# Softplus in four quadratic factors for four tiles at once, and expert weights counted by the sync queue, in a state-space mixer with a mixture of experts

## The edit

The polynomial is replaced by a product of four quadratics with complex roots, each written as a square plus a constant: log1p(u) = u * prod over f of ((a_f u + b_f)^2 + c_f). ACT makes the four squares of a whole group (256 columns, `softplus_squares`), DVE multiplies them up in four operations and adds the max in a fifth (`SP_OPS` is 5). The product with A stays as it was (two tiles at a time, function `rates`). All five operations stand in the `mid` of the first tile of the group before, one behind each of the first five levels; `rates` stand at the last level of the odd tiles. In the first stage one operation is done per conv step. POOL sets four more one-column constants at its start. SP takes over the counting of the weights: experts 0 to 3 ahead of its wait for the stored rows, experts 4 to 7 between their loads and the first `load_x`.

```diff
-LOG1P_DEGREE = 9
+LOG1P_DEGREE = 8
+FACTORS = LOG1P_DEGREE // 2
...
-        SPW, SPP = part(2 * HEADS), part(2 * HEADS)
...
+        SPP = part(GT * HEADS)
+        SPQ = part(FACTORS * GT * HEADS).rearrange("p (f c) -> p f c", f=FACTORS)
+        SPB = part(FACTORS)
...
+            def count_expert(e):
+                sp.wait_ge(expert_loaded[e], 3 * 16)
+                sp.sem_inc(experts_in, 1)
+
+            for e in range(EARLY):
+                count_expert(e)
             for par in range(2):
                 sp.wait_ge(o_stored[par], 16 * (TILES // 2))
             for e in range(EARLY, EXPERTS):
                 load_expert(e)
+            for e in range(EARLY, EXPERTS):
+                count_expert(e)
+
             def load_x(k, slot):
...
-            for e in range(EXPERTS):
-                pool.wait_ge(expert_loaded[e], 3 * 16)
-                pool.sem_inc(experts_in, 1)
-
...
+            def softplus_squares(g):
+
+                if g > 0:
+                    act.wait_ge(sp_chain, (g - 1) * SP_OPS + FACTORS)
+                for f in range(FACTORS):
+                    ins = nc.scalar.activation(SPQ[:, f, :], heads_of(DA, g * GT, GT), ACT.Square,
+                                               scale=FACTOR[f][0], bias=SPB[:, f:f + 1])
+                ins.then_inc(spq_made, 1)
...
                     nc.scalar.activation(ETS[par], bank[:, 2 * P:3 * P], ACT.Identity,
                                          bias=DPART[:, 0:1]).then_inc(a_moved, 1)
+                    if t % GT == 0 and t + GT < TILES:
+                        softplus_squares(t // GT + 1)
...
             nc.scalar.activation(DA[:, :], DA[:, :], ACT.Exp, scale=-1.0).then_inc(u_ready, 1)
+            act.wait_ge(u_ready, 1)
+            act.wait_ge(spb_made, 1)
+            softplus_squares(0)
...
-            def softplus(t, k):
+            def softplus(g, k):
+                dt, u = heads_of(DT, g * GT, GT), heads_of(DA, g * GT, GT)
                 if k == 0:
...
+                    dve.wait_ge(spq_made, g + 1)
+                else:
+                    dve.wait_ge(sp_chain, g * SP_OPS + k)
+                if k < FACTORS:
+                    ins = nc.vector.scalar_tensor_tensor(out=SPP, in0=SPQ[:, k, :], scalar=FACTOR[k][2],
+                                                         in1=u if k == 0 else SPP, op0=ALU.add, op1=ALU.mult)
+                else:
                     ins = nc.vector.scalar_tensor_tensor(out=dt, in0=dt, scalar=0.0, in1=SPP, op0=ALU.max, op1=ALU.add)
...
+                ins.then_inc(sp_chain, 1)
+            def rates(n):
...
+                dve.wait_ge(sp_chain, (n // 2 + 1) * SP_OPS)
+                tt(DAR[n % 2], heads_of(DT, 2 * n, 2).rearrange("p (c h) -> p c h", c=2).unsqueeze(2).to_broadcast(twice),
+                   EA[:, :].unsqueeze(1).unsqueeze(1).to_broadcast(twice), ALU.mult).then_inc(da_ready, 1)
...
+                if n < SP_OPS:
+                    softplus(0, n)
+                elif n < SP_OPS + 2:
+                    rates(n - SP_OPS)
...
-                        if first_of < TILES:
-                            for k in between[lev - 1]:
-                                softplus(first_of, k)
+                        later = t // GT + 1
+                        if later < GROUPS:
+                            if t % GT == 0 and lev <= SP_OPS:
+                                softplus(later, lev - 1)
+                            if t % 2 == 1 and lev == LEVELS - 1:
+                                rates(2 * later + t % GT // 2)
```

More of the change, by code:

```diff
@@ L88, in constant_matrices, with log1p_factors @@
     return np.stack([m.astype(np.float32) for m in mats], axis=1)
-def log1p_coefficients():
+def log1p_factors():
     cheb = np.polynomial.chebyshev.Chebyshev.interpolate(
         lambda u: np.log1p(u) / u, LOG1P_DEGREE, domain=[0, 1])
-    power = cheb.convert(kind=np.polynomial.Polynomial, domain=[-1, 1], window=[-1, 1])
-    return [float(c) for c in power(np.polynomial.Polynomial([0.5, 1.0])).coef]
+    lead = cheb.convert(kind=np.polynomial.Polynomial, domain=[0, 1], window=[0, 1]).coef[-1]
+    roots = [r for r in cheb.roots() if r.imag > 0]
+    assert len(roots) == FACTORS and lead > 0
+    return [(s ** 0.5, -s ** 0.5 * r.real, s * r.imag ** 2)
+            for r, s in zip(roots, [lead] + [1.0] * (FACTORS - 1))]
 BLOCKS = HB + XB
@@ L148, in mixer_moe_kernel @@
     A_P1 = 3 * GROUPS
-    COEF = log1p_coefficients()
+    FACTOR = [tuple(float(v) for v in f) for f in log1p_factors()]
     x_dram = x_in.rearrange("(t p) d -> p t d", p=P)
@@ L289, in mixer_moe_kernel @@
         a_written, a_moved, d_written, d_moved = sems("a_written a_moved d_written d_moved")
-        dve_chain, sp_chain = sems("dve_chain sp_chain")
+        dve_chain, sp_chain, spq_made, spb_made = sems("dve_chain sp_chain spq_made spb_made")
         x_loaded = [sem(f"x_loaded{g}") for g in range(GROUPS)]
@@ L316, in mixer_moe_kernel @@
         block = ctx.enter_context(nc.Block())
+        SP_OPS = FACTORS + 1
         def ident():
@@ L450, in _ @@
             nc.gpsimd.memset(MHALF[:, :], -0.5)
+            for f in range(FACTORS):
+                ins = nc.gpsimd.memset(SPB[:, f:f + 1], FACTOR[f][1])
+            ins.then_inc(spb_made, 1)
             nc.gpsimd.iota(IOTA.bitcast(I32), pattern=[[1, EXPERTS]], base=-EXPERTS,
@@ L1091, in _ @@
-            SOFTPLUS = LOG1P_DEGREE + 4
+                    dve.wait_ge(spq_made, g + 1)
[5 more added lines that the diff above has]
+                else:
+                    ins = nc.vector.scalar_tensor_tensor(out=dt, in0=dt, scalar=0.0, in1=SPP, op0=ALU.max, op1=ALU.add)
@@ L1093, in first_softplus @@
+                ins.then_inc(sp_chain, 1)
+            def rates(n):
+                twice = [P, 2, 2, HEADS]
+                dve.wait_ge(sp_chain, (n // 2 + 1) * SP_OPS)
+                tt(DAR[n % 2], heads_of(DT, 2 * n, 2).rearrange("p (c h) -> p c h", c=2).unsqueeze(2).to_broadcast(twice),
+                   EA[:, :].unsqueeze(1).unsqueeze(1).to_broadcast(twice), ALU.mult).then_inc(da_ready, 1)
             def first_softplus(n):
                 if n == 0:
-                    dve.wait_ge(u_ready, 1)
@@ L1097, in first_softplus @@
                     dve.wait_ge(ea_ready, 2)
-                for k in range(FIRST_SP * n, min(FIRST_SP * (n + 1), 2 * SOFTPLUS)):
-                    softplus(k // SOFTPLUS * 2, k % SOFTPLUS)
-            FIRST_SP = 4
+                if n < SP_OPS:
+                    softplus(0, n)
+                elif n < SP_OPS + 2:
+                    rates(n - SP_OPS)
             def carry(q):
@@ L1223, in add @@
                             dve.wait_ge(y_chain, t * Y_TILE + (lev + 1) // 2 + 1)
-                    first_of = t + 4 - t % 2
-                    half = (SOFTPLUS + 1) // 2
-                    todo = range(half) if t % 2 == 0 else range(half, SOFTPLUS)
-                    between = [todo[j:j + 1] if j < LEVELS - 2 else todo[j:] for j in range(LEVELS - 1)]
                     P_TILE, Y_TILE = LEVELS + 1, (LEVELS + 1) // 2
```

21 lines of the change are left out of this document (removed).

## What the kernel has to compute

```
xn = layernorm(x)
proj = xn @ in_proj_w.T                       # gate 512 | xBC 768 | dt 64
xBC = silu(causal_conv4(xBC) + conv_b)        # x 512 | B 128 | C 128
dt = softplus(dt + dt_bias)                   # 64 heads
A = -exp(A_log)
y = ssd(x * dt, dt * A, B, C) + D * x         # heads of 8, state of 128
s = rmsnorm(y * silu(gate)) * norm_w @ out_proj_w.T
e = argmax(sigmoid(xn @ router_w)), p = its probability
f = ((silu(xn @ gate_w[e]) * (xn @ up_w[e])) @ down_w[e]) * p
out = x + s * silu(f)
```

## Baseline

| what | value |
|---|---|
| median of 3 runs | 546.95 us (546.5 to 547.79) |
| the profiled execution, its own time | 545.88 us |
| its span, first to last instruction | 544.1 us |
| mean granted PE clock, share of full | 0.916 |
| busy: PE, DVE, ACT, POOL | 465.5, 398.3, 177.0, 288.1 us |
| mixer, about 80 to 380 us of the span; experts, about 380 to 531 us | |

### Profiler output for the unedited kernel

One profiled execution on the slowest core, in us unless ns is written; L12 is line 12 of the kernel. 1 busy time (PEld: TensorE's weight loads), 2 busy tenths in 40 slices (PEclk: granted clock), 3 DMA queues, 4 the chain that ended last, 5 costly groups with the idle time before them and its releaser, 6 DMA issues. The chain is left out here.

```text
span 544.1 us, 7366 instructions
## 1 busy us (share of the span) xinstructions
PE 465.5 (86%) x2270; PEld 338.3 (62%) x2271; DVE 398.3 (73%) x880; ACT 177.0 (33%) x385; POOL 288.1 (53%) x263
## 2 busy tenths in 40 slices
PE   1786677779998999988889999998959999999970
PEld 1772235566877777956576788997426665665650
DVE  5307898999999999998999999996205544544550
ACT  2541632332333323322323323221323434434420
POOL 3100749583678566586265598991025444444440
PEclk9999677987999979999779999987888999999995
DMA  8994210000000000000000000194863232232224
GB/s 273 295 169 53 104 52 1 1 1 11 9 3 11 10 1 10 11 10 11 1 1 11 11 10 12 39 343 155 311 217 106 87 103 81 88 106 78 68 59 173
DMA packets 27176, 42.10 MB, mean 77 GB/s; under 512 B 2980, under 2 KB 19880, under 8 KB 26952
## 3 DMA queue, kind: packets, MB, share of 16 engines
q1 hardware_dynamic: 23432, 30.53, 19.3%
q0 software_dynamic: 3712, 11.17, 6.9%
HBM read 31.42 MB, written 14.47 MB: 84 GB/s over the span
## 5 line engine op out<-in xcount | busy, mean ns | idle before, releaser
L494 POOL TENSOR_TENSOR ARENA<-ARENA 128x512 f32<-128x512 f32 x112 | 143.1, 1314 | 3.7 <-issue 2.5
L836 PEld LDWEIGHTS BANK<-ARENA 128*128 128x128 f32 x768 | 95.3, 204 | 12.4 <-DVE ARENA L1145 6.5
L836 PE MATMUL BANK<-ARENA 128*128 128x64 f32 x768 | 95.9, 287 | 6.5 <-DVE ARENA L1145 6.0
L788 PE MATMUL BANK<-ARENA,W_MAIN 128*128 128x512 f32 x160 | 82.5, 664 | 16.0 <-DVE ARENA L1145 12.5
L900 PE MATMUL BANK<-ARENA 128*128 x184 | 84.6, 603 | 1.7 <-ACT ARENA L708 1.6
L956 DVE TENSOR_TENSOR ARENA<-ARENA 128x256 f32<-128x256 f32 (+9 forms) x110 | 66.2, 602 | 3.3
L788 PEld LDWEIGHTS BANK<-ARENA,W_MAIN 128*128 128x128 f32 x160 | 32.1, 212 | 56.0 <-issue 31.0
L900 PEld LDWEIGHTS BANK<-ARENA 128*128 128x128 f32 x184 | 35.4, 194 | 37.3 <-issue 36.3
L1126 DVE SCALAR_TENSOR_TENSOR ARENA<-BANK,CONVC,ARENA 128x511 f32<-128x511 f32 (+2 forms) x72 | 53.4, 745 | 3.3 <-ACT ARENA L623 1.6
L557 POOL DMA_INDIRECT final_rows<-ARENA x23 | 24.4, 1060 | 54.7 <-DVE ARENA L956 54.7
L956 DVE TENSOR_TENSOR BANK<-BANK,ARENA 128x256 f32<-128x256 f32 (+1 forms) x112 | 51.8, 463 | 0.8
(11 more groups left out here) (130 smaller groups left out, 755.7 us busy)
## 6 DMA issues: line engine op xcount, KB each, us to landing
ARENA<-in_w_gate SPq DMA_DIRECT2D x8, 512.0 KB, 8.4
ARENA<-in_w_up SPq DMA_DIRECT2D x8, 512.0 KB, 9.3
ARENA<-in_w_down SPq DMA_DIRECT2D x8, 512.0 KB, 10.2
ARENA<-x_by_expert SPq DMA_DIRECT2D x23, 129.0 KB, 3.2
mixer_rows<-ARENA SPq DMA_DIRECT2D x16, 128.5 KB, 2.0
ARENA<-in_x SPq DMA_DIRECT2D x4, 512.0 KB, 5.7
mixer_rows<-in_x SPq DMA_DIRECT2D x1, 2048.0 KB
out_dram<-final_rows SPq DMA_DIRECT2D x4, 512.0 KB, 6.1
```

The costliest lines, as they stand in the source:

```text
L494: nc.gpsimd.tensor_tensor(out=XS[par][:, slot, :].rearrange("p (a h) -> p a h", a=HD), in0=E2[par][:, slot, :].unsqueeze(1).to_broadcast([ ...
L788: ins = nc.tensor.matmul(bank[:, :], lhsT=W_MAIN[:, k, i * P:(i + 1) * P], rhs=XNT[:, k, t * GW:(t + 1) * GW], start=(k == 0), stop=(k == ...
L836: ins = nc.tensor.matmul(bank[:, at:at + 64], lhsT=XS[par][:, lev - 1, blk * P:(blk + 1) * P], rhs=odd(GM[par][:, lev - 1, :], lev), start ...
```

## On the chip

New time over old: 0.9729, so faster.

| | before | after |
|---|---|---|
| median, same chip | 547.37 us (4 runs, 546.5 to 549.03) | 532.3 us (4 runs, 531.15 to 533.9) |
| ratio | | 0.9729, 95% interval 0.9706 to 0.9752 |
| the profiled execution, its own time; span | 545.88; 544.1 us | 533.9; 532.1 us |
| mean granted PE clock | 0.916 | 0.922 |
| busy: PE, DVE, ACT, POOL | 465.5, 398.3, 177.0, 288.1 | 460.3, 373.2, 183.0, 287.2 us |

The forecast of 532 us was met, inside its range. Two single executions stood far off and are left out of the ratios as slow, one of the kernel before beside runs 11 and 12 (554.73 us) and one of the six of run 12 (2568.83 us; without it that run's median is 511.9).

What follows compares the result with a forecast made beforehand. DVE was taken to set the mixer's pace, PE close behind. Gains of 2.8 (first stage), 10.8 (mixer) and 1.6 (experts), 15.2 in all, took the profiled 545.9 to 530.7, or 532 us against the median; range 519 to 543.

Steps and rivals of the forecast that it cites:

- the mixer: Mixer: PE's stops behind light tiles and half-clock tails go, gain 10.8 us, bounds 1 to 24.
- The place of DVE's gain: Mixer groups: first tile gains nothing, second about 1.6 us, the two light tiles nearly all the rest of 8.
- Rival 1: Mixer: DVE alone is the bound, all 24 us count, 518.5 us as a median; chance 0.13.
- DVE's time: Mixer: 96 narrow operations (about 43 us) go, wide ones take 0.65 each; DVE loses 24 us.
- Rival 2: Mixer: PE keeps its stops, only first stage and experts count, 542.5 us as a median; chance 0.12.
- First stage: Before the mixer: shorter DVE work, less about 1.9 us for ACT's squares, gain 2.8 us, bounds 0 to 5.
- The end of tile 15: Mixer's end: last 48 matmuls 2.7 us shorter, and 1.7 from full clock in the groups behind.
- Experts: Expert stage: earlier gathers shorten PE's stop, then ended by tile 4's rows; gain 1.6 us, bounds -2 to 4.
- The slower rival: `mid` of tiles 0, 4, 8: POOL holds up every wide operation, 1.8 us each; 548.5 us median; chance 0.05.
- Later squares: Mixer: ACT's three later sets of four squares, some 2 us each, cost nothing.

Runs made afterwards that it cites:

- runs 11: Changed kernel with eight unused matmuls added on PE ahead of the mixer's last `tail`: 532.95 us, ratio 0.9716.
- run 12: Changed kernel plus tiles 4-7 rows on ACT's queue, later W_OUT scaling, wide operations in third tile's convolution steps, eight unused matmuls before last `tail`: 512.0 us.
- run 1: Changed kernel with the weight counting put back on POOL, so the new softplus alone: 533.5 us, ratio 0.9747.
- Run 8: Changed kernel with wide operations in the third tile's convolution steps, the fifth and first product with A early in its `mid`: 525.6 us, ratio 0.9604.
- run 2: Kernel before with only the weight counting moved from POOL to SP, old softplus kept: 546.2 us, ratio 0.9986.
- run 5: Changed kernel with all five wide operations in the third tile's `mid`, products with A ending the third and fourth: 534.8 us, ratio 0.977.

## Afterwards

### Why the prediction was right, step by step

**The time: luck in part.** 532 against 532.3 is closer than the parts of the sum. Between the two profiles 12.0 of the 15.2 us are there: 3.9 for 2.8 in the first stage, 7.1 for 10.8 in the mixer, nothing for 1.6 in the rounds of the experts, and 0.9 behind them. By the medians it is 15.1, and the other profiles of the same first stage say why that can be: it gained more than the profile of the change shows, and made up for the mixer and the experts, which gained less. That the gain is the softplus's is shown (run 1); how it falls to the stages was forecast wrongly.

**The place of DVE's gain: right.** It said that seven operations for five in the first tile gain nothing and that the rest falls into tiles where PE leads. PE's lead even shrank by 1.3 us over tiles 0 and 1, where the first wide operations took 1.37, 0.72, 0.72, 0.54 and 0.42 us, then grew behind each light tile: 3.8 to tile 4, 2.6 to tile 8, as forecast in 3.0 and 2.4. Run 8 shows the same from the other side. Rival 1, with all of DVE's time counted, is excluded by the time (518.5 as a median) and by its own condition that PE never holds DVE up: DVE now waits 10.4 us for PE at `head`. Rival 2, that PE keeps its stops, is excluded by the stop at tile 4, which is gone.

**DVE's time: mis-sized.** A wide operation that isn't held up takes 0.43, below the lower bound of 0.49, which came from an expert row. The 20 cost 11.6 us (6.4, 2.6 and 2.6 for L1104), 0.58 each, near the 0.65 taken. The 96 narrow ones (twelve for each pair of tiles, ten of them steps of the polynomial, not eleven) took about 41.4 us by their rows, not the 43 that the prediction drew from two kinds of them. And row lengths add up to more than DVE's time, since its rows overlap: one of 0.29 us begun at 104.94 is followed at 105.15. With an estimated 0.08 less for each of 76 operations fewer, some 6 us of the sum were never DVE's time. Its busy time fell by 25.1, where the prediction had 24 in the mixer and 4.7 ahead of it; other rows changed too (L1176 took 18.7 us, as L1196 14.9), so this split is an estimate.

**First stage: right mechanism, too small.** 3.9 in these profiles instead of 2.8, and more in others. The squares did hold DVE for ACT (3.37 for 1.63, so 1.7, about the 1.9 taken); what they left was larger: 3.9 + 1.7 = 5.6 came off DVE's path, where the low end of the bounds, 4.7, was taken. (24 at 0.29 less five at 0.49 are 4.5.) Why this stage varies by 2 us between executions is open.

**The end of tile 15: the step that failed.** The prediction counted the shorter 48 matmuls (2.7) and full clock behind them (1.7) as gain. The matmuls did shorten, from 8.00 to 5.41 in the chain after:

```profile
352.31 5.41 PE BANK L866 x48
```

But run 2 shows that this is worth nothing: DVE, in step with POOL, sets the start of the last `tail`, 10.46 to 10.47 us behind POOL's last L509 in all three kernels. Both run without a gap there, and no run tells which of the two leads. What moved it is POOL, whose last tiles begin when DVE has finished tile 11, which the prediction had named only as the reason for PE. POOL's timeline after, and the rows of before:

```profile
300.38 1.65 POOL L540 TENSOR_TENSOR ARENA<-ARENA 128x512 f32<-128x512 f32 x1 [2.23 <-DVE ARENA L986]
...
315.37 1.68 POOL L540 TENSOR_TENSOR ARENA<-ARENA 128x512 f32<-128x512 f32 x1
...
353.49 1.73 POOL L529 TENSOR_TENSOR ARENA<-ARENA 128x512 f32<-128x512 f32 x1
```

```profile
312.29 1.65 POOL L520 TENSOR_TENSOR ARENA<-ARENA 128x512 f32<-128x512 f32 x1 [5.77 <-DVE ARENA L956]
...
328.25 1.65 POOL L520 TENSOR_TENSOR ARENA<-ARENA 128x512 f32<-128x512 f32 x1 [2.61 <-DVE ARENA L956]
```

It is 11.9 and 12.9 us earlier, and 12.7 at its last L509; so is the last `tail`, where PE stands 1.91 us, falls to half clock (granted 0.50) and gives back 3.65 - 1.97 = 1.7. So behind tile 8, where the prediction had 1.0 + 2.7 + 1.7 = 5.4, PE's lead grew by 3.7 to the begin of the last `tail` and kept 2.0 behind it. PE, quicker than what it waits for, lost its clock by it.

**Experts: right mechanism, 1.0 instead of 1.6 at the stop, and nothing behind it.** The gathers passed the weights (the first at 375.81, rows in use at 381.88), PE's stop was ended by the rows of tile 4, and it lasted 6.44 us. The weights ended some 24.9 us behind the mixer's end (393.7 to 368.87) and not 22.4 as before, 2.4 more, for the 1.4 allowed, which no row of before had shown; counting, issue and landing took 3.1 instead of 3.4. What the sum left out is the round behind the stop: it takes 7.22 us before (408.81 to 416.03, granted 0.67 from 408.9 to 413.0) and 8.21 after, at 0.50, and that gives the 1.0 back. Run 2's 0.8 isn't told from nothing either.

**The slower rival** needed 1.8 us for each wide operation. (Its seven narrow ones are 3.1 us at the prediction's own 0.445, not 3.4; that changes nothing.) The price was about right, but POOL was mostly idle at the place. Of the fifteen wide operations in the mixer six overlap a row of POOL, and these took 0.54 to 1.37 us; the nine others took 0.42 or 0.43. POOL's seven products, then the first wide operation, at tiles 0 and 4:

```profile
93.13 9.37 POOL L514 TENSOR_TENSOR ARENA<-ARENA 128x512 f32<-128x512 f32 x7
...
164.79 8.84 POOL L514 TENSOR_TENSOR ARENA<-ARENA 128x512 f32<-128x512 f32 x7
```

```profile
98.58 1.37 DVE L1101 SCALAR_TENSOR_TENSOR ARENA<-ARENA,DA 128x256 f32<-128x256 f32 x1
...
173.95 0.43 DVE L1101 SCALAR_TENSOR_TENSOR ARENA<-ARENA,DA 128x256 f32<-128x256 f32 x1
```

At tile 0 the products run until 102.50, under the first three of the five operations, and L529 behind them under the fourth; at tile 4 they end at 173.63, just ahead of the first. The lock rule of the Trainium skill (SBUF — State Buffer, "Who interferes with whom") agrees with the six. The rival took POOL to be running each time, and that is where it was wrong.

**Later squares:** no wait of DVE for them shows in its timeline in the mixer, as said.

### What to carry to other kernels

Saved engine time is worth what the tile makes of it: find the tiles where the engine leads, and move its spare work out of them, but to a place ahead of every reader (run 5 lost for want of that, run 8 won 6.7 us). A load that is late because it stands behind others wants another queue, not an earlier line (3.2 us for the line, 8.6 for the queue). Before an engine's shorter stretch is counted as gain, ask what it waits for next: the next wait can swallow it, and PE's clock with it. And a stage whose length varies from execution to execution (here the first, by 2.3 us) wants several profiles before its gain is read from one.

### What was not expected of the hardware

SP's issues grew long while earlier loads were still under way: the first eight loads of the late weights took 0.38 to 0.57 us each to issue, the last four 1.3 to 2.0. Why is not shown. The eighth and the tenth:

```profile
374.84 0.57 SPq L381 DMA_DIRECT2D ARENA<-in_w_up  x1
...
376.93 2.03 SPq L379 DMA_DIRECT2D ARENA<-in_w_gate  x1
```

The rows of a DVE timeline overlap in places by some 0.08 us, so that a sum of row lengths is more than the engine's time. And a wide operation with two SBUF inputs cost 0.42 or 0.43 us wherever no row of POOL overlapped it in the mixer, and up to 1.37 where one did.
